# Two matmuls instead of three per block in the second stage, with a cross half that ScalarE copies and GpSimd adds

## The chip, the cores and the metric

One core of one Trainium2 chip. The metric is device time in microseconds of one launch, the median of several runs. A difference is told against the kernel before on the same chip.

## The reference

With x of 2048 x 512 and adj of 2048 x 2048, all float32, the reference reduces to:

```python
A = (adj + adj.T) * 0.5
A = A + eye(2048)
deg = A.sum(axis=1)
dinv = where(deg > 0, deg ** -0.5, 0)
z = (dinv[:, None] * A * dinv[None, :]) @ x     # normalised adjacency times x
y = adj @ z
out = layernorm(x + y)                          # over the 512 columns, eps 1e-5
```

So there are two products of 2048 x 2048 with 2048 x 512, the second of them with adj as it is, and then a layernorm by rows.

## The kernel before

Float32 accuracy comes from splitting each operand into a high part in the rounded format fp32r and a low part, the rest; three matmuls, high x high, high x low and low x high, make one product (`passes`). ScalarE writes high parts (an ACTIVATE Copy into an fp32r tile), VectorE writes low parts (raw minus high).

*Stage one* makes z. Row and column blocks of adj are loaded, transposed on TensorE, added, and summed into degrees while the first blocks are multiplied; then `multiply_rest` goes through the remaining eleven row panels (`REST`), 16 tiles of 3 matmuls 512 wide each. ScalarE's `rest_high` and VectorE's and GpSimd's `rest_low` make the parts of a panel two panels ahead. After each panel `z_after` scales it out of PSUM, GpSimd makes differences of quarters of z (`z_difference`), and both parts of them are kept: B11, T1 to T4, B21, B22. Each is a block of 128 rows by 512 columns, the 256 columns of the high part beside the 256 of the low part.

At the same time adj is read a second time, as "half panels" `h` of strips (`load_strips`, four DMAs by SyncE). VectorE transposes each (`turn`, two STREAM_TRANSPOSE, L998), and SyncE stores it to a scratch tensor in DRAM (`keep_turned`). SyncE's loop waits for turn h, issues the strips of h + 2, then the store of h. There are 32 half panels. `EARLY_TURNS`, two more turns and the list `HALVES` say how many are turned ahead of and beside each panel of stage one, in all `LATE`; the others are turned in stage two, one per tile, out of a single buffer (`strips_late`, `turned_late`).

*Stage two* makes adj @ z by a scheme with seven products instead of eight: for a pair of row blocks (i and i + 8) the four sides a11, a12, a21, a22, each 128 rows by 1024 columns of adj (turned, so that they are stationary), are combined to s1 = a21 + a22, s2 = s1 - a11, s4 = a12 - s2, s3 = a11 - a21, and each product is one side by one block of z. Such a pair is called a tile in the text; there are 8, with products s = 0 to 6 each, j = 7 i + s running over all 56 (`LAST`). A product is 8 blocks (c) of three matmuls 256 wide. `PRODUCTS` gives the order, `acc_x` (two banks, by tile), `acc_y` and `acc_z` are PSUM accumulators. acc_x goes through products 0, 2, 4 and 6 without a restart: after product 0 its sum belongs to one quarter of the output, after product 2 to another, and so on, so VectorE must have added each state to the output rows `xy` (preloaded with x) before TensorE goes on. The semaphores: `s_sum` counts sums of sides, `s_hi2` and `s_lo2` parts, `s_mm2` products done, `s_c` products added.

The engines run in their written order. ScalarE: `side_high(j)` (L832) into a ring of four buffers, for which product j - 4 must be done, and `normalise` of the tile before. VectorE, for each s of tile i: `add_product(i, s)` (L1106), at s = 3 one late turn, at s = 1 to 4 a sum of sides for tile i + 1 (`side_sum`, L1086), at s = 5 and 6 `statistics`, then `side_low(j + 4)` (L1093). GpSimd: two small operations and a power per row block (`rstd_of`). TensorE: `multiply2(i, s)` waits for `s_lo2` and for the adds named in `seen`. SyncE: the sides of tile i + 1, then stores of the tile before, the next x rows, the late half's store, the next late strips.

## Time and profile before

Three runs took 394.61, 395.06 (median) and 396.01 us. The profiled execution took 395.9 us; its span in the trace is 394.1 us.

| engine | busy us | share of the span | instructions |
|---|---|---|---|
| TensorE, matmuls | 380.3 | 97% | 2457 |
| TensorE, weight loads | 343.5 | 87% | 2457 |
| VectorE (DVE) | 311.8 | 79% | 514 |
| ScalarE (ACT) | 170.9 | 43% | 254 |
| GpSimd (POOL) | 120.0 | 30% | 162 |

DMA moved 80.15 MB at a mean of 203 GB/s. The chain of waits that ended last runs through TensorE for 73% of the span, VectorE for 11%, DMA for 6%, pure issue for 5%. Matmuls are pipelined and overlap, so a busy TensorE says only that it did not stop; how fast it goes is read from the distance between the starts of its matmuls. Stage two begins at 222.6 us and its last matmul starts at 388.4 us.

### The profile page before, as it was taken

To read this page: it belongs to the slowest core of one execution; us is meant where nothing else is said; L and a number is where in the kernel's file an instruction comes from. 1 tells how busy PE (TensorE), PEld (TensorE's weight loads), DVE (VectorE), ACT (ScalarE), POOL (GpSimd) and SP (SyncE) were. 2 spreads that over 40 slices of the span, in tenths; PEclk is the share of its full clock that TensorE was granted. 3 is DMA by queue.
4 is the path that set the end of the run, shared out by engine and by line. 5 is a ranking of instruction groups with operands and counts; after the bars stand their busy time and mean duration, and the time that the engine had idled before them with its cause. 6 is when DMAs were issued, how large, how long until landed. Compare 5 with 4: busy or idle time off the path is not lost.

```text
span 394.1 us, 6771 instructions
## 1 busy us (share of the span) xinstructions
PE 380.3 (97%) x2457; PEld 343.5 (87%) x2457; DVE 311.8 (79%) x514; ACT 170.9 (43%) x254; POOL 120.0 (30%) x162
## 2 busy tenths in 40 slices
PE   8989999999999999999999977999999999999994
PEld 7877887888888888888888877999999999999994
DVE  1677888887766779977765789998989999999744
ACT  1655445533344444534342442545363636354520
POOL 1155755632223245524221120404040404040301
PEclk9999999999999999999999999999999999999999
DMA  7999865467364776677777694859595769564001
GB/s 219 343 343 346 229 214 176 142 201 243 111 213 130 248 261 211 222 245 241 258 267 195 176 238 139 232 193 231 188 229 191 212 205 223 191 181 140 28 27 55
DMA packets 69009, 80.15 MB, mean 203 GB/s; under 512 B 6256, under 2 KB 55280, under 8 KB 68976
## 3 DMA queue, kind: packets, MB, share of 16 engines
q1 hardware_dynamic: 68976, 79.72, 67.0%
q8 instruction: 20, 0.33, 0.3%
q14 instruction: 13, 0.11, 0.1%
HBM read 58.72 MB, written 20.97 MB: 202 GB/s over the span
## 4 chain that ended last, share of the span: by engine, by line
PE 73%; DVE 11%; DMA 6%; issue 5%; SPq 3%; ACT 1%; POOL 0%; POOLq 0%; DVEq 0%; ACTq 0%
PE ps L567 21%; PE ps L569 21%; PE ps L568 21%; DMA turned_rows<-turned 5%; PE ps L603 4%; DVE turned L998 3%; PE ps L611 2%; PE ps L573 2%; SPq L400 2%; SPq L416 1%; DVE s L1086 1%; DMA a<-turned_rows 1%; DVE store_lo L968 1%; DVE store_lo L972 1%; PE ps L584 1%
## 5 line engine op out<-in xcount | busy, mean ns | idle before, releaser
L567 PE MATMUL ps<-store_lo,ring 128*128 128x256 f32 x328 | 93.0, 284 | 4.0 <-DVE xy L1106 4.0
L568 PE MATMUL ps<-store_lo,ring 128*128 128x256 f32 x328 | 92.8, 283 | 0.0
L567 PE MATMUL ps<-u_hi,w_hi 128*128 128x512 f32 x176 | 69.6, 396 | 0.0
L569 PE MATMUL ps<-u_hi,store_lo 128*128 128x512 f32 x176 | 68.5, 389 | 0.0
L568 PE MATMUL ps<-u_lo,w_hi 128*128 128x512 f32 x176 | 68.5, 389 | 0.0
L567 PEld LDWEIGHTS ps<-store_lo,ring 128*128 128x128 f32 x328 | 62.9, 192 | 4.6 <-DVE a_r L1093 2.9
L998 DVE STREAM_TRANSPOSE turned<-strips 128x512 f32<-128x512 f32 x52 | 52.3, 1087 | 17.2 <-DMA turned_rows<-turned 16.9
L568 PEld LDWEIGHTS ps<-store_lo,ring 128*128 128x128 f32 x328 | 63.0, 192 | 0.0
L554 POOL TENSOR_SCALAR minus_mean<-mean_var 128x1 f32<-128x1 f32 x14 | 15.5, 1106 | 108.6 <-DVE mean_var L1116 108.6
L832 ACT ACTIVATE ring<-s 128x1024 fp32r<-128x1024 f32 x24 | 25.5, 1061 | 47.3 <-PE ps L569 41.8
L832 ACT ACTIVATE ring<-a 128x1024 fp32r<-128x1024 f32 x32 | 33.6, 1055 | 25.5 <-PE ps L569 20.9
L569 PE MATMUL ps<-store_lo,a_r 128*128 128x256 f32 x152 | 43.0, 283 | 0.0
L569 PE MATMUL ps<-store_lo,s_r 128*128 128x256 f32 x152 | 43.0, 283 | 0.0
L787 ACT ACTIVATE w_hi<-store 128x512 fp32r<-128x512 f32 x40 | 22.2, 620 | 39.1 <-PE ps L569 32.0
L569 PEld LDWEIGHTS ps<-u_hi,store_lo 128*128 128x128 f32 x176 | 33.0, 188 | 7.0
L567 PEld LDWEIGHTS ps<-u_hi,w_hi 128*128 128x128 f32 x176 | 33.1, 188 | 6.5
L568 PEld LDWEIGHTS ps<-u_lo,w_hi 128*128 128x128 f32 x176 | 33.1, 188 | 6.3
L568 PE MATMUL ps<-z_early_r,ring 128*128 128x256 f32 x120 | 34.0, 283 | 0.0
L567 PE MATMUL ps<-z_early_r,ring 128*128 128x256 f32 x120 | 34.0, 283 | 0.0
L1106 DVE TENSOR_TENSOR xy<-ps,xy 128x256 f32<-128x256 f32 x56 | 23.5, 420 | 12.2 <-PE ps L569 12.1
L1093 DVE TENSOR_TENSOR a_r<-a,ring 128x1024 fp32r<-128x1024 f32 x24 | 29.4, 1223 | 4.3 <-ACT ring L832 3.4
L968 DVE TENSOR_TENSOR store_lo<-store,w_hi 128x512 fp32r<-128x512 f32 x31 | 24.9, 850 | 7.1 <-ACT w_hi L787 7.1
(124 smaller groups left out, 825.4 us busy)
## 6 DMA issues: line engine op xcount, KB each, us to landing
a<-turned_rows SPq DMA_DIRECT2D x128, 128.0 KB, 3.2
strips<-adj SPq DMA_DIRECT2D x104, 128.0 KB, 3.0
turned_rows<-turned SPq DMA_DIRECT2D x26, 512.0 KB, 3.6
u_x<-x SPq DMA_DIRECT2D x16, 256.0 KB, 4.4
xy<-x SPq DMA_DIRECT2D x16, 256.0 KB, 2.9
out<-xy SPq DMA_DIRECT2D x16, 256.0 KB, 3.6
lots_s<-adj SPq DMA_DIRECT2D x13, 256.0 KB, 4.4
strips_late<-adj SPq DMA_DIRECT2D x24, 128.0 KB, 3.2
```

Of the source, the lines that this page charges most:

```text
L400: sp.dma_start(strips_of(h)[S * s:S * s + S].rearrange("p u g c -> p u (g c)"), a_strips[m, e, s]).then_inc(s_strip[e], 16)
L554: nc.gpsimd.tensor_scalar(minus_mean[:, j:j + 1], mean_var[:, j, 0:1], -1.0, None, ALU.mult).then_inc(s_mean, 1)
L567: nc.tensor.matmul(out_, hi, mov_hi, start=first, stop=False, skip_group_check=onto)
L568: nc.tensor.matmul(out_, hi, mov_lo, start=False, stop=False, skip_group_check=onto)
L569: return nc.tensor.matmul(out_, lo, mov_hi, start=False, stop=last, skip_group_check=onto)
L603: last = nc.tensor.transpose(tp[bank_of(k, i)][:, b - b0], src[:, 0], ident[:])
L787: nc.scalar.activation(hi_of(n)[:, CB * c:CB * c + CB], store[:, CB * c:CB * c + CB, REST[n] - 1], ACT.Copy).then_inc(s_hi, 1)
L832: nc.scalar.activation(ring[j % RING], raw_of(j), ACT.Copy).then_inc(s_hi2, 1)
L968: nc.vector.tensor_tensor(store_lo[:, tiles, REST[n] - 1], store[:, tiles, REST[n] - 1], hi_of(n)[:, tiles], ALU.subtract).then_inc(s_lo, 1)
L998: nc.vector.transpose(turned_of(h)[:, :, g].rearrange("p t (q u) -> p u t q", u=NS), strips_of(h)[:, :, g].rearrange("p u (t b) -> p u t b ...
L1093: nc.vector.tensor_tensor(low_of(j), raw_of(j), ring[j % RING], ALU.subtract).then_inc(s_lo2, 1)
L1106: nc.vector.tensor_tensor(y, acc, y, ALU.add).then_inc(s_c, 1)
```

## The change

Each block of a product is two matmuls: the high side times high and low block of z together, 512 wide, into a whole bank (`z_both`), and the low side times the high block, 256 wide, into the bank's first half. The first half then holds high x high and low x high, the second half, the cross half, high x low. VectorE adds the first half to the output rows as before. ScalarE copies the cross half to one of four buffers (`keep_cross`), after VectorE's add (`s_c`), and signals `s_cp`; GpSimd adds the copy to the same rows (`add_cross`) and signals `s_cx`. TensorE waits for `s_c` and `s_cp` before it goes on in an accumulator, VectorE waits for `s_cx` where its add falls on the same quarter, and ahead of statistics. The very last product has three matmuls 256 wide.

The order of products becomes a11, a12, s2, s1, s3, s4, a22: a12 needs no sum. s3 is made by GpSimd (`third_sum`, after the cross add of s = 2 of the tile before). VectorE's late turn moves from s = 3 to s = 5, the sums are at s = 1 to 3, the statistics of the first row block stand at s = 6 and those of the second at s = 0 of the next tile, both behind `side_low`. ScalarE's `normalise` moves to j % 7 = 5 and 6.

In stage one, from half panel 3 on (`FIRST_TURNS`) ScalarE issues the stores (`keep_some`) and waits for the turn in its own queue. LATE is 27, with 3 halves instead of 2 beside one panel, so five are late. SyncE's loop in stage two asks for the sides of tile i + 1 first, then stores the late half turned in the tile before and loads the next late strips.

```diff
-    HALVES = [2, 3, 2, 2, 2, 3, 3, 3, 1]
-    LATE = 26
-
-    PRODUCTS = [("a11", B11), ("s1", T1), ("s2", T2), ("s4", B22), ("s3", T3), ("a12", B21), ("a22", T4)]
+    HALVES = [2, 3, 2, 2, 3, 3, 3, 3, 1]
+    FIRST_TURNS = 3
+    LATE = 27
+
+    PRODUCTS = [("a11", B11), ("a12", B21), ("s2", T2), ("s1", T1), ("s3", T3), ("s4", B22), ("a22", T4)]
     RING = 4
...
+        a12_lo_first = at("a12_lo_first", [P, HK, P], F32R, w_hi_at + SLOT)[:]
...
+        cross = at("cross", [P, 4, H], F32, zs_at)
...
+
+        def z_both(c, b):
+
+            if c < ON_FLY and b in (B11, B21, B22):
+                return z_early_r[:, Z_PLACE[c], (B11, B21, B22).index(b)]
+            if c < ON_FLY:
+                p, q = REST[c], b - T1
+            elif b in (T2, T3, T4):
+                p, q = KK[c] + HK, b - T2
+            else:
+                p, q = KK[c], (B11, T1, B21, B22).index(b)
+            return store_lo[:, CB * q:CB * q + CB, p - 1]
...
-        acc_x = [ps[:, 0, 0:H], ps[:, 1, 0:H]]
-        acc_y, acc_z = ps[:, 2, 0:H], ps[:, 3, 0:H]
+        acc_x = [ps[:, 0], ps[:, 1]]
+        acc_y, acc_z = ps[:, 2], ps[:, 3]
...
-        SUMS = ["s1", "s2", "s4", "s3"]
+        SUMS = ["s1", "s2", "s4"]
...
         def low_of(j):
             i, (name, _) = j // 7, PRODUCTS[j % 7]
+            if j == 1:
+                return a12_lo_first
             return side_r[i % 2]["a11_lo" if name == "a11" else name]
...
+        PLACES = ((0, 0), (0, 0), (0, 1), (1, 1), (1, 1), (0, 1), (1, 0))
...
-                done = {"a11": 1, "a12": 6, "a21": 5, "a22": 7}[name]
+                done = {"a11": 1, "a12": 2, "a21": 5, "a22": 7}[name]
                 if i >= 2:
                     sp.wait_ge(s_mm2, 7 * (i - 2) + done)
-                    if name in ("a11", "a22"):
-                        sp.wait_ge(s_sum, 4 * (i - 2) + 4)
+                    if name == "a11":
+                        sp.wait_ge(s_s3, i - 1)
...
-                keep_turned(h)
+                if h < FIRST_TURNS:
+                    keep_turned(h)
...
-            load_strips(LATE)
             for i in range(PAIRS):
                 if i + 1 < PAIRS:
                     for e in range(2):
-                        if 2 * i + 4 > LATE // 2:
+                        if 2 * i + 4 > LATE // 2 and i >= 5:
                             sp.wait_ge(s_kept[e], 16 * (2 * i + 4))
                     for name in ("a21", "a22", "a11", "a12"):
                         load_side(i + 1, name)
+                if LATE < LATE + i <= 2 * NB:
+                    keep_turned(LATE + i - 1)
+                if LATE + i < 2 * NB:
+                    load_strips(LATE + i)
                 if i >= 1:
                     for r in range(2):
                         store_out(i - 1, r)
                 if i + 1 < PAIRS:
                     load_x(i + 1)
-                if LATE + i < 2 * NB:
-                    keep_turned(LATE + i)
-                if LATE + i + 1 < 2 * NB:
-                    load_strips(LATE + i + 1)
...
+            def third_sum(i):
+                f = side_f[i % 2]
+                pool.wait_ge(s_sum, 3 * i + 2)
+                nc.gpsimd.tensor_tensor(f["s3"], f["a11"], f["a21"], ALU.subtract).then_inc(s_s3, 1)
...
+                if n == len(REST) - 1:
+                    third_sum(0)
...
-            for q in range(2 * PAIRS):
-                rstd_of(q)
+            def add_cross(i, s):
+                e, j = i % 2, 7 * i + s
+                r, h = PLACES[s]
+                kept = LAST - 3 if j == LAST - 1 else j
+                pool.wait_ge(s_cp, kept + 1)
+                pool.wait_ge(s_c, kept + 1)
+                pool.wait_ge(s_x2[e], 32 * (i // 2 + 1))
+                y = xy[e][:, r, h * H:h * H + H]
+                nc.gpsimd.tensor_tensor(y, cross[:, kept % 4], y, ALU.add).then_inc(s_cx, 1)
+
+            for i in range(PAIRS):
+                add_cross(i, 0)
+                if i > 0:
+                    rstd_of(2 * i - 1)
+                for s in range(1, 3):
+                    add_cross(i, s)
+                if i + 1 < PAIRS:
+                    third_sum(i + 1)
+                for s in (3, 4, 5, 6) if i < PAIRS - 1 else (3, 4, 6, 5):
+                    add_cross(i, s)
+                rstd_of(2 * i)
+            rstd_of(2 * PAIRS - 1)
...
-                acc = (acc_x[i % 2], acc_z, acc_x[i % 2], acc_z, acc_x[i % 2], acc_y, acc_x[i % 2])[s]
-                seen = (7 * (i - 1), 7 * (i - 1) + 4, 7 * i + 1, 7 * i + 2, 7 * i + 3, 7 * (i - 1) + 6, 7 * i + 5)[s]
+                acc = (acc_x[i % 2], acc_y, acc_x[i % 2], acc_z, acc_x[i % 2], acc_z, acc_x[i % 2])[s]
+                seen = (7 * (i - 1), 7 * (i - 1) + 2, 7 * i + 1, 7 * (i - 1) + 6, 7 * i + 3, 7 * i + 4, 7 * i + 5)[s]
                 pe.wait_ge(s_lo2, j + 1)
                 if seen > 0:
                     pe.wait_ge(s_c, seen)
+                    pe.wait_ge(s_cp, seen)
                 hi, lo = ring[j % RING], low_of(j)
+                onto = s in (2, 4, 5, 6)
                 for c in range(HK):
                     if i == 0 and c == HK - 1:
                         pe.wait_ge(s_zl, 4 * c + (1 if b == B11 else 2 if b == T1 else 3 if b in (B21, B22) else 4))
-                    last = passes(acc, hi[:, KK[c]], lo[:, KK[c]], z_part(c, b, 1, 0)[:, 0], z_part(c, b, 1, 1)[:, 0],
-                                  s in (0, 1, 5) and c == 0, c == HK - 1, s in (2, 3, 4, 6))
+                    if j == LAST - 1:
+                        last = passes(acc[:, 0:H], hi[:, KK[c]], lo[:, KK[c]], z_part(c, b, 1, 0)[:, 0],
+                                      z_part(c, b, 1, 1)[:, 0], False, c == HK - 1, True)
+                        continue
+                    if c > 0:
+                        nc.tensor.matmul(acc[:, 0:H], lo[:, KK[c]], z_part(c, b, 1, 0)[:, 0], start=False, stop=False,
+                                         skip_group_check=True)
+                    last = nc.tensor.matmul(acc, hi[:, KK[c]], z_both(c, b), start=not onto and c == 0,
+                                            stop=c == HK - 1, skip_group_check=onto)
+                    if c == 0:
+                        nc.tensor.matmul(acc[:, 0:H], lo[:, KK[c]], z_part(c, b, 1, 0)[:, 0], start=False, stop=False,
+                                         skip_group_check=True)
                 last.then_inc(s_mm2, 1)
...
+            keeps = list(range(FIRST_TURNS, LATE))
+
+            def keep_some(n):
+                for _ in range(n):
+                    h = keeps.pop(0)
+                    act.wait_ge(s_turn, 2 * h + 2)
+                    act.dma_start(scratch[TURNED[h // 2], h % 2],
+                                  turned[h % 2].rearrange("p t g c -> p t (g c)")).then_inc(s_kept[h % 2], 16)
...
                 if name in SUMS:
-                    act.wait_ge(s_sum, 4 * i + SUMS.index(name) + 1)
+                    act.wait_ge(s_sum, 3 * i + SUMS.index(name) + 1)
+                elif name == "s3":
+                    act.wait_ge(s_s3, i + 1)
                 else:
...
+            def keep_cross(i, s):
+                j = 7 * i + s
+                if j >= 4:
+                    act.wait_ge(s_cx, j - 3)
+                elif j == 0:
+                    act.wait_ge(s_zd, 4 * HK - 1)
+                elif j == 2:
+                    act.wait_ge(s_zd, 4 * HK)
+                    act.wait_ge(s_zl, 4 * HK - 1)
+                act.wait_ge(s_c, j + 1)
+                acc = (acc_x[i % 2], acc_y, acc_x[i % 2], acc_z, acc_x[i % 2], acc_z, acc_x[i % 2])[s]
+                nc.scalar.activation(cross[:, j % 4], acc[:, H:D], ACT.Copy).then_inc(s_cp, 1)
...
             act.wait_ge(s_dhalf, 1)
+            keep_some(1)
             rest_high(2)
-            z_after(0)
-            rest_high(3)
-            z_after(1)
-            for n in range(2, len(REST) - 2):
-                rest_high(n + 2)
+            keep_some(1)
+            for n in range(len(REST) - 2):
+                if n >= 2:
+                    rest_high(n + 2)
+                keep_some(1)
                 z_after(n)
+                if n == 0:
+                    rest_high(3)
+                keep_some(HALVES[n] - 1)
             z_after(len(REST) - 2)
             side_high(0)
             side_high(1)
-            side_high(2)
             act.wait_ge(s_mm, len(REST))
             z_made(HK - 1, NB - 1 - G, z_bot, s_zb)
             act.wait_ge(s_zb, HK)
             z_high(HK - 1, B21, 2, blocks(z_bot, 2))
+            side_high(2)
             side_high(3)
+            keep_cross(0, 0)
             act.wait_ge(s_zd, 4 * HK)
             z_high(HK - 1, T2, 3, z_part(HK - 1, T2, 3, 1, False))
             for j in range(RING, LAST):
                 side_high(j)
-                if j % 7 == 3 and j > 7:
+                if j > RING:
+                    keep_cross((j - RING) // 7, (j - RING) % 7)
+                if j % 7 == 5 and j > 7:
                     normalise(2 * (j // 7) - 2)
-                if j % 7 == 4 and j > 7:
+                if j % 7 == 6 and j > 7:
                     normalise(2 * (j // 7) - 1)
+            for s in range(3, 6):
+                keep_cross(PAIRS - 1, s)
...
-                        dve.wait_ge(s_mm2, 7 * (i - 2) + 2)
+                        dve.wait_ge(s_mm2, 7 * (i - 2) + 4)
...
-                elif name == "s4":
+                else:
                     dve.wait_ge(s_raw["a12"][e], loaded)
                     if i >= 2:
                         dve.wait_ge(s_mm2, 7 * (i - 2) + 4)
                     a, b, op = f["a12"], f["s2"], ALU.subtract
-                else:
-                    a, b, op = f["a11"], f["a21"], ALU.subtract
                 if n > 0:
-                    dve.wait_ge(s_sum, 4 * i + n)
+                    dve.wait_ge(s_sum, 3 * i + n)
...
-                r, h = ((0, 0), (1, 1), (0, 1), (0, 1), (1, 1), (0, 0), (1, 0))[s]
-                acc = (acc_x[e], acc_z, acc_x[e], acc_z, acc_x[e], acc_y, acc_x[e])[s]
+                r, h = PLACES[s]
+                acc = (acc_x[e], acc_y, acc_x[e], acc_z, acc_x[e], acc_z, acc_x[e])[s]
                 if s == 0:
                     dve.wait_ge(s_x2[e], 32 * (i // 2 + 1))
-                before = {3: 3, 4: 2, 5: 1}.get(s)
+                before = {1: 1, 4: 4, 5: 3}.get(s)
                 if before:
-                    dve.wait_ge(s_c, 7 * i + before)
+                    dve.wait_ge(s_cx, 7 * i + before)
+                if j == LAST - 1:
+                    dve.wait_ge(s_cx, LAST - 1)
                 dve.wait_ge(s_mm2, j + 1)
                 y = xy[e][:, r, h * H:h * H + H]
-                nc.vector.tensor_tensor(y, acc, y, ALU.add).then_inc(s_c, 1)
+                nc.vector.tensor_tensor(y, acc[:, 0:H], y, ALU.add).then_inc(s_c, 1)

             def statistics(q):
                 i, r = q // 2, q % 2
                 dve.wait_ge(s_c, 7 * i + (6 if r == 0 else 7))
+                dve.wait_ge(s_cx, 7 * i + (7 if r == 1 or i == PAIRS - 1 else 6))
...
             side_low(0)
             side_sum(0, 1)
+            dve.wait_ge(s_mm, len(REST))
             side_low(1)
+            dve.wait_ge(s_zh, 4 * HK - 1)
+            z_low(HK - 1, B21, 2, blocks(z_bot, 2))
             side_sum(0, 2)
             side_low(2)
-            dve.wait_ge(s_zh, 4 * HK - 1)
-            z_low(HK - 1, B21, 2, blocks(z_bot, 2))
             add_product(0, 0)
+            dve.wait_ge(s_zh, 4 * HK)
+            z_low(HK - 1, T2, 3, z_part(HK - 1, T2, 3, 1, False))
             side_low(3)
             add_product(0, 1)
-            dve.wait_ge(s_zh, 4 * HK)
-            z_low(HK - 1, T2, 3, z_part(HK - 1, T2, 3, 1, False))
-            side_sum(0, 3)
+            add_product(0, 2)
             for i in range(PAIRS):
                 for s in range(7):
-                    if 7 * i + s >= 2:
+                    if 7 * i + s >= 3:
                         add_product(i, s)
-                    if s == 3 and turns:
+                    if s == 5 and turns:
+                        if i == 0:
+                            dve.wait_ge(s_mm2, 2)
                         turn_some(1)
-                    if 1 <= s <= 4 and i + 1 < PAIRS:
+                    if 1 <= s <= 3 and i + 1 < PAIRS:
                         side_sum(i + 1, s - 1)
-                    if s >= 5:
+                    side_low(7 * i + s + RING)
+                    if i == PAIRS - 1 and s >= 5:
                         statistics(2 * i + s - 5)
-                    side_low(7 * i + s + RING)
+                    elif i < PAIRS - 1 and s == 6:
+                        statistics(2 * i)
+                    if i > 0 and s == 0:
+                        statistics(2 * i - 1)
                     if i == PAIRS - 1 and s >= 5:
                         normalise(2 * i + s - 5)
```

## Rows read from the trace of the kernel before

**Rows 1.** Busy time by stretch: stretch, its length, busy us (instructions), clock, DMA, GB/s.

```profile
157.00:212.00 55.00, 55.00 (x245) 45.53 (x244) 42.36 (x53) 21.23 (x39) 17.59 (x17) 1.00 0.71 239
...
300.00:386.00 86.00, 86.00 (x719) 86.00 (x718) 72.19 (x94) 39.63 (x44) 18.09 (x24) 1.00 0.53 154
```

**Rows 2.** TensorE's timeline in both stages: start us, duration us, line, operation, tiles.

```profile
104.25 0.39 PE L567 MATMUL ps<-u_hi,lots_r 128*128 128x512 f32 x1
...
105.84 0.39 PE L568 MATMUL ps<-u_lo,lots_r 128*128 128x512 f32 x1
...
260.03 0.28 PE L567 MATMUL ps<-store_lo,ring 128*128 128x256 f32 x1
...
262.91 0.28 PE L567 MATMUL ps<-z_early_r,ring 128*128 128x256 f32 x1
```

**Rows 3.** Timeline of DVE and ACT in tile 4, around a late turn.

```profile
320.04 2.08 DVE L998 STREAM_TRANSPOSE turned_late<-strips_late 128x512 f32<-128x512 f32 x2
321.96 1.21 DVE L1086 TENSOR_TENSOR s<-a,s 128x1024 f32<-128x1024 f32 x1
...
322.51 1.06 ACT L832 ACTIVATE ring<-s 128x1024 fp32r<-128x1024 f32 x1 [1.82 <-PE ps L569]
...
323.10 1.20 DVE L1093 TENSOR_TENSOR a_lo_r<-a,ring 128x1024 fp32r<-128x1024 f32 x1
324.22 0.41 DVE L1106 TENSOR_TENSOR xy<-ps,xy 128x256 f32<-128x256 f32 x1
324.56 1.20 DVE L1086 TENSOR_TENSOR a<-a,a 128x1024 f32<-128x1024 f32 x1
```

**Rows 4.** Waits of TensorE: who for whom, us together, times, longest.

```profile
PE ps L567 <- DVE xy L1106: 4.0, 3, 2.7
```

**Rows 5.** Groups by line and shape: count | busy us, mean ns | idle before.

```profile
L968 DVE TENSOR_TENSOR store_lo<-store,w_hi 128x512 fp32r<-128x512 f32 x31 | 24.9, 850 | 7.1 <-ACT w_hi L787 7.1
...
L489 POOL TENSOR_TENSOR col_acc<-col_acc,store 128x1024 f32<-128x1024 f32 x1 | 2.4, 2385 | 2.6 <-DVE u_lo L959 2.6
...
L968 DVE TENSOR_TENSOR store_lo<-store,w_next 128x512 fp32r<-128x512 f32 x3 | 1.9, 684 | 0.0
...
L745 ACT ACTIVATE store<-ps 128x256 f32<-128x256 f32 x3 | 1.1, 377 | 1.2 <-PE ps L611 1.2
```

**Rows 6.** Timeline of DVE, POOL and SyncE's queue where DVE and POOL overlap.

```profile
38.36 2.11 POOL L489 TENSOR_TENSOR col_acc<-col_acc,store 128x896 f32<-128x896 f32 x1 [1.83 <-DVE u_lo L959]
...
39.74 1.28 DVE L926 TENSOR_TENSOR col_acc<-col_acc,lots_s 128x512 f32<-128x512 f32 x1
...
158.45 0.59 SPq L406 DMA_DIRECT2D turned_rows<-turned  x1
...
204.68 0.74 POOL L518 TENSOR_TENSOR store<-store,z_top 128x256 f32<-128x256 f32 x1
...
225.31 1.76 DVE L1093 TENSOR_TENSOR s_r<-s,ring 128x1024 fp32r<-128x1024 f32 x1
...
226.06 1.60 POOL L518 TENSOR_TENSOR store<-store,z_top 128x256 f32<-128x256 f32 x1
...
227.74 1.06 POOL L518 TENSOR_TENSOR store<-z_bot,store 128x256 f32<-128x256 f32 x1
228.13 0.41 DVE L1106 TENSOR_TENSOR xy<-ps,xy 128x256 f32<-128x256 f32 x1
```

**Rows 7.** Timeline of DVE at the end of the kernel.

```profile
386.40 0.69 DVE L1111 BATCH_NORM_STATS2 stats<-xy 128x6 f32<-128x512 f32 x1
387.23 0.18 DVE L1116 BATCH_NORM_AGGREGATE mean_var<-stats 128x2 f32<-128x6 f32 x1
...
388.26 0.55 DVE L1126 TENSOR_SCALAR xy<-xy,mean_var,rstd 128x512 f32<-128x512 f32 x1 [0.66 <-POOL rstd L559]
388.75 0.42 DVE L1106 TENSOR_TENSOR xy<-ps,xy 128x256 f32<-128x256 f32 x1
```

3 lines of the change are left out of this document (added).

## The prediction

> **What bounds the kernel now.** The first view to read is the table of busy time by stretch. From 300 to 386 us of the span TensorE is busy in all 86 of 86 us at the full granted clock of 1.00 (2.4 GHz), VectorE (DVE) in 72.2, ScalarE (ACT) in 39.6, GpSimd (Pool) in 18.1 [rows 1]. So the second stage, some 166 us of the 394, is set by how densely matmuls follow each other, and DVE at 84% is next in line. The second view is TensorE's timeline: 24 steps between matmuls 256 wide take 2.88 us, 0.120 each, seven steps between those 512 wide take 1.59, 0.227 each [rows 2]. A tile of seven products is 7 x 24 x 0.120 = 20.16 us. The third view, one tile on DVE and ACT, shows how late DVE is. ACT starts on a finished product at once (322.51), DVE's add of the same product starts at 324.22, 1.7 us later, because the late half panel's two transposes (1.92 us from start to start) and two other operations are queued ahead of it [rows 3]. That add matters: products 2, 4 and 6 of a tile pile up in one accumulator, so TensorE may not start on the next of them before DVE has read the last. TensorE waited three times for exactly this, with DVE's add as releaser, 4.0 us together and 2.7 at the longest [rows 4]; all three lie in the first tile, where DVE is latest. From tile 1 on, no wait.
>
> **The change, part by part.** *Two matmuls a tile.* Three passes of 256 cost 0.360 us; 512 + 256 cost 0.227 + 0.120 = 0.347. Eight blocks make a product 2.78 us where it was 2.88, a tile 19.43 where it was 20.16; over 55 products the most that can come of it is 5.7 us. The columns are the same 768: what is saved is one of three weight changes. Were nothing saved there, 5.7 us would be missing.
>
> *What comes in for it.* Each product leaves a cross half in PSUM. ACT copies it: 128x256 out of PSUM, 0.38 us [rows 5]. Pool adds it: 128x256 with two inputs in SBUF, 0.74 us alone [rows 6]. Pool also takes over the third sum, 128x1024, for which the accumulation of that size took 2.39 us [rows 5]; it leaves DVE, where it was 1.13 us from start to start [rows 3]. ACT's busy time, 39.6/86 of a tile or 9.3 us, becomes 9.3 + 7 x 0.38 = 12; Pool's, 4.2, becomes 4.2 + 7 x 0.74 + 2.4 = 11.8. Both have room as a sum. DVE without disturbance: ten operations with two SBUF inputs at 1.13, seven adds at 0.34, two statistics at 0.69 + 0.18 [rows 7], in all 15.4 us a tile, and 17.3 with transposes, against 19.43.
>
> *What that ignores.* DVE and Pool hold each other up. At 38.36 Pool begins a 2.11 us addition; DVE's 512-wide addition, issued at 39.74, takes 1.28 us and ends 0.55 us after Pool's, while its kind alone takes 0.68 [rows 5, 6]. Near 226 DVE's 1.21 becomes 1.76 and Pool's 0.74 becomes 1.60, just after it 1.06: each waits until the other's instruction is through. DVE's add out of PSUM is left alone (0.41 beside a Pool operation) [rows 6]. So a cross add that meets DVE's two-input work costs DVE up to 0.55 us, and the third sum up to 2.2 (2.39 less about 0.19 of lead-in, that being what 0.74 leaves beside 0.55).
>
> The Trainium skill, page "SBUF — State Buffer", section "Who interferes with whom", says in my words that a DVE instruction with two SBUF inputs and a GpSimd instruction that reads SBUF exclude each other, and that whichever is first keeps the shared ports for its whole length. Read as plain sharing instead, DVE's subtractions being a quarter longer on average (850 against 684 ns) would put the add of product 4 at 1.9 us late and the tile near 19.7; by the rule it is 3.0 us late and the tile 20.9. The pair at 38.36 behaves as the rule says.
>
> *One tile, walked.* The durations are those above: 1.13 for a sum or low part, 0.34 for an add from start to start, 0.55 and 2.2 for Pool's hold of the ports; a low part cannot begin before ACT's high part (1.06 [rows 3]) is through. Let E0 to E6 be the ends of a tile's products, 2.78 apart, E0 = 0. Statistics of the tile before end on DVE near 3.2; the add of product 1 waits for Pool's cross add of product 0 and starts at 3.3 (0.5 after E1). Then come a sum and a low part, 1.13 each, with 0.3 of waiting for Pool: the add of product 2 starts at 6.05. Its sum waits 0.2 for the cross add of product 1 and ends at 7.7; the cross add of product 2 has been waiting and takes the ports for 0.55; the low part ends at 9.25. Now the add of product 3 runs, and the third sum, queued since 8.3, takes the ports from 9.25 to 11.45. DVE's third own sum stands behind it until 12.55, the cross add of product 3 takes 0.55, the low part ends at 14.1. So the add of product 4 starts at 14.1, that is E4 + 3.0, and ends at 14.5; ACT's copy behind it (0.38 and two handovers of about 0.1) lets TensorE start product 6 at 15.1. It could have started at 13.7. The stall is 1.4 us, the tile 19.43 + 1.4 + 0.07 for the restart = 20.9, where it was 20.16. In tiles 1 to 4 the transposes, now behind the add of product 5, carry some 0.2 us into the next tile: 21.1. Bounds of the stall: 0 if Pool's operations fall into DVE's gaps, 2.1 if Pool's small operations before them run late by another 1 us.
>
> *Raw products first.* a12 needs no sum, so product 1 waits for a load alone, and the sum s1 is due two products later. That takes DVE work from ahead of product 1, but in tile 0 TensorE's stalls are DVE's lateness with adds [rows 4], and to these come the port waits, the wait for ACT's copies and a third sum in the middle. By the same walk products 2, 5 and 6 of tile 0 wait some 2.1, 2.6 and 2.1 us, with the 0.7 gained by the matmuls some 1.2 us over before. Bounds: all 4.0 us of waits and 0.7 gained, or 3 lost.
>
> *ScalarE's stores, one more half turned early, sides before late halves.* SP spent 0.59 us on a store's issue [rows 6] and puts it behind the next strips' four issues; from ACT it goes out as soon as the turn ends. TensorE is busy in 55 of the 55 us from 157 to 212 [rows 1], so the start of stage two is set by its last panel: I take 0. ACT now stands in its queue until a turn ends; behind it are the high parts of a panel two panels ahead (10.9 us each), which covers it. Without that cover a late turn would cost its excess, up to 3 us. The reordered SP loop asks for sides before late halves: 0, with sides no longer behind a turn.
>
> *The last tile and the end.* Tile 7 has no sums to make: six products at 0.104 less, -0.6. At the end the first row's last statistics now wait for copy and cross add after the add of product 5: 0.38 + 0.74 and three handovers, some 1.3 us. Before, DVE went from that row's scaling at 388.26 straight into the last add at 388.75 [rows 7], so the delay passes to the end: +1.3.
>
> Sum: tiles 1 to 4, 4 x 0.94 = +3.8; tiles 5 and 6, 2 x 0.74 = +1.5; tile 0, +1.2; tile 7, -0.6; end, +1.3: +7.2. The profiled execution took 395.9 us (span 394.1 and 1.8 around it); it becomes 403.1. The three runs have their median at 395.06, 0.84 lower, so 402.
>
> **Rivals.** *The other side: TensorE stays the bound.* Place: products 2 to 4 of each tile. Price: tiles 1 to 6 gain 0.73 each (-4.4), tile 7 -0.6, tile 0 about -2.5, the end +1.3: -6.2, 389. It decides from the point where the add of product 4 is at most 1.6 us late (2.78 less 0.42 for the add, 0.38 for the copy and some 0.4 for handovers and the matmuls still under way). For it: by sums no engine is full, DVE idles after products 4, 6 and 0, and before the change an add as late as 1.7 us cost nothing. Against: the third sum cannot start before DVE's second sum, so it lands just ahead of that add.
> *Half and half.* The stall is 0.7 us a tile, as much as the matmuls give: tiles 0 to 6 as before, -0.6 and +1.3: 395.8.
> *More than that.* ACT, waiting for a turn, holds up a panel, or DVE, 17.3 + 4 us in tiles with transposes, sets the pace: another 4 to 8 us, 406 to 410.
>
> **How the numbers follow.** The walk's case, 397 to 407, has 0.57; TensorE-bound, 386 to 393, 0.25; half and half, 393 to 397, 0.12, split 0.04, 0.05 and 0.03 over faster, same and slower; worse than 407, 0.06. A measurement of this kernel can tell about 0.3%, 1.2 us, from no change. Faster 0.25 + 0.04 = 0.29, same 0.05, slower 0.57 + 0.03 + 0.06 = 0.66. The range 388 to 407 leaves out the worst case and the lowest part of the TensorE-bound one; the likeliest case alone has 397 to 407.
>
> **What would show it.** The step from one product to the next at 2.78 us where TensorE does not stop; a stall of 1 to 2 us before product 6 of every tile from 1 to 6, released by ACT's copy; DVE's third own sum at about 2 to 3 us instead of 1.2; Pool's cross adds between 0.74 and 1.9; tiles of 20.9 to 21.1 us; 6.7 us instead of 5.4 from the last matmul to the end of the span. I am wrong if TensorE runs through tiles 1 to 6 without stalls, if DVE's two-input operations stay at 1.2 us beside Pool's, or if stage two starts more than 1 us away from 222.6.

## The result, and the profile after

The changed kernel takes 422.84 us (421.51 to 425.39), against 395.32 for the kernel before: 1.070 times as long, with an interval of 1.068 to 1.073. The forecast was 402, with 388 to 407 around it. The direction is right, the size is not: 21 us more than the forecast, and 18 more than the 403.1 that it gave for a profiled execution. The profiled execution took 421.5 us, its span is 419.7.

The page of the changed kernel: the busy line, the clock row, and groups (count | busy us, mean ns | idle before and what ended it).

```profile
PE 387.1 (92%) x2017; PEld 326.4 (78%) x2017; DVE 327.2 (78%) x506; ACT 188.9 (45%) x309; POOL 216.5 (52%) x226
...
PEclk9999999999999999999998898999999989989898
...
L597 POOL TENSOR_TENSOR xy<-cross,xy 128x256 f32<-128x256 f32 x56 | 70.2, 1258 | 42.1 <-ACT cross L916 42.1
...
L553 POOL TENSOR_TENSOR a<-a,a 128x1024 f32<-128x1024 f32 x8 | 27.0, 3372 | 12.0 <-DVE s L1177 12.0
```

TensorE is busy for 387 us although it issues 440 matmuls fewer (2017 against 2457). The clock row has slices below 9, all in the second stage; before, the granted clock was 1.00 up to the last matmul. Pool's two new kinds of work cost 1.26 and 3.37 us each, where 0.74 and 2.39 are their lengths alone [rows 5, 6].

Busy time by stretch, columns as in [rows 1] (stretch, its length, busy us of PE, PEld, DVE, ACT and POOL, clock, DMA, GB/s):

```profile
157.00:212.00 55.00, 54.84 (x243) 45.08 (x241) 42.92 (x51) 20.30 (x36) 15.44 (x15) 1.00 0.74 240
...
226.68:248.00 21.32, 17.28 (x80) 14.53 (x80) 18.50 (x17) 10.14 (x15) 11.72 (x8) 0.85 0.63 144
...
291.90:313.80 21.90, 19.85 (x114) 17.08 (x113) 20.48 (x24) 12.36 (x19) 17.16 (x15) 1.00 0.71 193
...
300.00:386.00 86.00, 79.80 (x437) 68.77 (x436) 76.31 (x86) 47.46 (x69) 66.46 (x55) 0.96 0.62 172
...
359.00:382.50 23.50, 21.42 (x115) 18.40 (x114) 18.96 (x22) 12.28 (x19) 18.12 (x15) 0.93 0.52 136
```

The row from 300 to 386 answers to that of [rows 1]: TensorE, full before, now stands still for 6.2 of 86 us, and the clock is 0.96. The rows of single tiles part the two: at 291.90 a tile of 21.90 us has 2.05 us without a matmul and the full clock; at 359.00 the pause is 2.08, but the tile is 1.6 longer, at a clock of 0.93. Pool is busy in 17 of 22 us.

Waits (who for whom: us together, times, longest):

```profile
PE ps L780 <- ACT cross L916: 18.1, 9, 2.2
...
DVE turned L1091 <- DMA strips<-adj: 15.5, 11, 4.4
...
DVE xy L1199 <- POOL xy L597: 4.9, 11, 0.6
```

The first line answers to [rows 4]: nine waits instead of three, 18.1 us instead of 4.0, and the releaser is ACT's copy. Which operation was late ahead of it, the timeline of one tile shows, around its product 6 (start us, duration us):

```profile
289.59 1.77 DVE L1184 TENSOR_TENSOR a_r<-a,ring 128x1024 fp32r<-128x1024 f32 x1
290.24 1.72 POOL L597 TENSOR_TENSOR xy<-cross,xy 128x256 f32<-128x256 f32 x1
...
291.28 0.41 DVE L1199 TENSOR_TENSOR xy<-ps,xy 128x256 f32<-128x256 f32 x1
291.61 1.42 DVE L1177 TENSOR_TENSOR s<-a,s 128x1024 f32<-128x1024 f32 x1
...
291.91 3.39 POOL L553 TENSOR_TENSOR a<-a,a 128x1024 f32<-128x1024 f32 x1
...
292.96 3.42 DVE L1184 TENSOR_TENSOR a_lo_r<-a,ring 128x1024 fp32r<-128x1024 f32 x1
...
295.25 1.71 POOL L597 TENSOR_TENSOR xy<-cross,xy 128x256 f32<-128x256 f32 x1
...
295.60 0.40 PE L780 MATMUL ps<-store_lo,ring 128*128 128x512 f32 x1
...
297.00 0.42 DVE L1199 TENSOR_TENSOR xy<-ps,xy 128x256 f32<-128x256 f32 x1 [0.62 <-POOL xy L597]
...
297.52 0.38 ACT L916 ACTIVATE cross<-ps 128x256 f32<-128x256 f32 x1 [3.24 <-DVE xy L1199]
...
298.05 0.47 PE L780 MATMUL ps<-store_lo,ring 128*128 128x512 f32 x1 [2.05 <-ACT cross L916]
```

Read it from its last line up. Product 6 starts at 298.05, after ACT's copy of product 4 (297.52), after DVE's add of it (297.00), after Pool's cross add of product 3 (295.25), which the add must not overtake. That cross add and DVE's low part (292.96, 3.42 us where the same kind takes 1.22 alone) are held back by Pool's third sum, and the third sum itself, issued at 291.91, stands until DVE's sum, issued 0.3 us earlier, is through. Each instruction ends just after the other engine's does.

The Trainium skill, page "SBUF — State Buffer", section "Who interferes with whom", calls this an exclusive lock for the length of an instruction; the trace agrees: 3.42 us less 1.22 is 2.2 us of standing still, the hold that the forecast had taken.

From trace to trace, the 25.6 us of the span come from three places. Stage two starts 4.1 us later (226.68, was 222.57). From its first to its last matmul it takes 185.96 us instead of 165.86. From there to the end it is 7.04 instead of 5.68.

### The profile page after: what moved, and what is told of

The parts are those of the page before. It is cut to its first block and busy times, and to the rows that moved or that the text cites. A ratio compares the mean times of both kernels' runs of the same rounds, so it can differ in the third digit from the quotient of the medians.

```text
span 419.7 us, 6122 instructions
## 1 busy us (share of the span) xinstructions
PE 387.1 (92%) x2017; PEld 326.4 (78%) x2017; DVE 327.2 (78%) x506; ACT 188.9 (45%) x309; POOL 216.5 (52%) x226
## 5 line engine op out<-in xcount | busy, mean ns | idle before, releaser
L780 PE MATMUL ps<-store_lo,ring 128*128 128x512 f32 x320 | 119.7, 416 | 16.1 <-ACT cross L916 16.1
L597 POOL TENSOR_TENSOR xy<-cross,xy 128x256 f32<-128x256 f32 x56 | 70.2, 1258 | 42.1 <-ACT cross L916 42.1
L780 PEld LDWEIGHTS ps<-store_lo,ring 128*128 128x128 f32 x320 | 62.0, 199 | 31.3 <-issue 13.7
L1091 DVE STREAM_TRANSPOSE turned<-strips 128x512 f32<-128x512 f32 x54 | 54.0, 1079 | 15.5 <-DMA strips<-adj 15.5
L780 PE MATMUL ps<-z_early_r,ring 128*128 128x512 f32 x120 | 45.6, 406 | 4.6 <-DVE a_lo_r L1184 2.6
L916 ACT ACTIVATE cross<-ps 128x256 f32<-128x256 f32 x55 | 20.8, 378 | 40.3 <-DVE xy L1199 38.7
L778 PE MATMUL ps<-store_lo,s_r 128*128 128x256 f32 x136 | 38.7, 284 | 0.0
L778 PE MATMUL ps<-store_lo,a_r 128*128 128x256 f32 x126 | 37.9, 301 | 0.0
L847 ACT ACTIVATE w_hi<-store 128x512 fp32r<-128x512 f32 x40 | 22.2, 619 | 30.3 <-DVE turned L1091 23.3
L553 POOL TENSOR_TENSOR a<-a,a 128x1024 f32<-128x1024 f32 x8 | 27.0, 3372 | 12.0 <-DVE s L1177 12.0
L510 POOL TENSOR_TENSOR col_acc<-col_acc,store 128x128 f32<-128x128 f32 (+8 forms) x19 | 20.5, 1078 | 23.3 <-DVE u_lo L1052 18.0
L1184 DVE TENSOR_TENSOR s_r<-s,ring 128x1024 fp32r<-128x1024 f32 x24 | 30.1, 1253 | 3.0 <-ACT ring L903 3.0
```

The source lines that it names most:

```text
L553: nc.gpsimd.tensor_tensor(f["s3"], f["a11"], f["a21"], ALU.subtract).then_inc(s_s3, 1)
L597: nc.gpsimd.tensor_tensor(y, cross[:, kept % 4], y, ALU.add).then_inc(s_cx, 1)
L778: nc.tensor.matmul(acc[:, 0:H], lo[:, KK[c]], z_part(c, b, 1, 0)[:, 0], start=False, stop=False, skip_group_check=True)
L780: last = nc.tensor.matmul(acc, hi[:, KK[c]], z_both(c, b), start=not onto and c == 0, stop=c == HK - 1, skip_group_check=onto)
L847: nc.scalar.activation(hi_of(n)[:, CB * c:CB * c + CB], store[:, CB * c:CB * c + CB, REST[n] - 1], ACT.Copy).then_inc(s_hi, 1)
L1091: nc.vector.transpose(turned_of(h)[:, :, g].rearrange("p t (q u) -> p u t q", u=NS), strips_of(h)[:, :, g].rearrange("p u (t b) -> p u t b ...
```

## The experiments

Times are medians, ratios are against the kernel before. Where the changed kernel is the base, a gain is counted from its 422.84.

**Third sum back on DVE.** The added function is the old subtraction, issued at the end of step 4.

```diff
-                if i + 1 < PAIRS:
-                    third_sum(i + 1)
...
+                    if s == 4 and i + 1 < PAIRS:
+                        third_sum_here(i + 1)
```

> The third sum goes back from Pool to DVE, at s = 4; all else as in the changed kernel (422.84 us). Theory A (Pool's third sum, which holds the ports some 3 us, puts DVE's add of product 4 late): the pause before product 6 goes from 2.2 us to under 0.5 in tiles 1 to 6, with it the half-clock stretches of tiles 1 and 4 to 6; tiles come to 19.5 to 20.2 us, the kernel to 398 to 403. Rival B (the seven cross adds and DVE's load as a whole make the pause): DVE has 1.13 us a tile more, the pauses stay at 1 to 2.5 us, 413 to 425.

406.33 us, ratio 1.028 (1.026 to 1.031): 16.5 us less, between the ranges of the two theories. The pause before product 6 is down to some 0.5 us, and after tile 0 no stretch falls below the full clock: the half clock costs 1.3 us in stage two, where it costs 9.2 in the changed kernel, so about half of the gain is clock. A tile now looks like this:

```profile
289.60:310.66 21.06, 20.39 (x114) 17.14 (x114) 20.26 (x25) 12.23 (x19) 13.42 (x14) 1.00 0.72 200
```

DVE is busy in 20.3 of 21.06 us: it sets the pace, and TensorE stops three times for 0.3 to 0.5 us. With Pool's cross adds alone, a tile with a turn thus takes 20.9 to 21.1 us, where it was 20.16 before the change.

**No cross adds.** Pool's 56 additions become fills of one column; the output lacks the cross halves.

```diff
-                nc.gpsimd.tensor_tensor(y, cross[:, kept % 4], y, ALU.add).then_inc(s_cx, 1)
+                nc.gpsimd.memset(spare[:, j:j + 1], 0.0).then_inc(s_cx, 1)
```

> Pool's cross adds become a fill of one column each (the output then lacks the cross halves); the third sum stays on Pool. Theory A (the third sum alone, ahead of the add of product 4, makes TensorE pause): a pause of 0.3 to 1 us before product 6 of tiles 1 to 6, smaller than 2.2 because DVE comes to it earlier; no half clock there; 401 to 407. Rival B (cross adds and third sum only together): no pause over 0.2 us, 397 to 401. Rival C (the third sum alone costs all of it): pauses of 1.8 us and more, 412 to 423.

401.16 us, ratio 1.014 (1.012 to 1.016): 21.7 less, with the third sum still on Pool. One tile, and its timeline on Pool and DVE:

```profile
310.80:330.58 19.78, 19.78 (x114) 17.07 (x113) 19.19 (x24) 12.21 (x19) 8.66 (x14) 1.00 0.75 208
...
284.16 3.33 POOL L554 TENSOR_TENSOR a<-a,a 128x1024 f32<-128x1024 f32 x1 [0.31 <-DVE s L1178]
...
285.51 3.06 DVE L1178 TENSOR_TENSOR s<-a,s 128x1024 f32<-128x1024 f32 x1
...
289.63 0.41 DVE L1200 TENSOR_TENSOR xy<-ps,xy 128x256 f32<-128x256 f32 x1
```

The third sum still holds DVE up, for some 1.8 us (3.06 against 1.22), yet TensorE pauses for 0.1 us a tile. It is issued as soon as its operand is made, ahead of DVE's third sum, and the add of product 4 follows 1.85 us after its product's end (289.63; the first matmul of product 6 shows the end of product 5 at 290.56, a product is 2.78). In the changed kernel Pool's queue is still at the cross adds of products 1 and 2 then, the third sum comes behind DVE's third sum, and the add is 3.95 late (297.00 by the same count). Neither of Pool's two new tasks has the price of the two together: pauses of 0.1 with the third sum alone, 0.3 to 0.5 three times a tile with the cross adds alone, 2.2 in a row with both.

**Neither: no cross adds, third sum on DVE.** Both edits above.

> As the run before, and the third sum on DVE, so that Pool reads nothing big in stage two (the output lacks the cross halves). Theory A (what is left with the third sum on DVE, 3 pauses of 0.3 to 0.5 us in each of tiles 1 to 5, is Pool's cross adds holding the ports): all of them go, tiles are 19.4 to 19.5 us, which is what two matmuls give at most; 397 to 400 against 406.3 with the cross adds. Rival B (DVE's own load makes those pauses): they stay at 0.2 to 0.5 us, 403 to 406.

397.89 us, ratio 1.007 (1.005 to 1.008). No pause in tiles 1 to 7:

```profile
319.43:338.86 19.43, 19.43 (x113) 16.94 (x112) 18.50 (x25) 11.95 (x18) 5.28 (x14) 1.00 0.75 204
```

The row has the length of the forecast's tile, 19.43; from the start of one tile to the next it is 19.56 to 19.60 us here, because a matmul 512 wide and one 256 wide in turn take 0.350 us and not 0.227 + 0.120. Still this is not below the kernel before: stage two is 3.6 us shorter than there (162.2 against 165.9), but begins 4.1 later (226.70) and has 0.7 more behind its last matmul. So even with the cross halves left out altogether and the third sum back on DVE, the rest of the change gains nothing.

**Cross halves by DVE.** No copies, no Pool adds; DVE adds both halves from PSUM and makes the third sum.

```diff
+                nc.vector.tensor_tensor(y, both, y, ALU.add).then_inc(s_cx, 1)
+                dve.wait_ge(s_cx, j + 1)
                 nc.vector.tensor_tensor(y, acc[:, 0:H], y, ALU.add).then_inc(s_c, 1)
```

> No copies by ScalarE and no cross adds by Pool: DVE adds both halves out of PSUM, one after the other, and makes the third sum. Theory A (DVE's time is what counts): two dependent adds are 0.45 us a product more on DVE, 19.7 us a tile and 21.6 with transposes; tiles 1 to 5 some 21.5 us, 404 to 409, close to the 406.3 with Pool's cross adds. Rival B (only the held ports count, DVE's own work has room): tiles of 19.5 us, 397 to 401.

408.48 us, ratio 1.033 (1.031 to 1.035). With Pool out of the way, tiles 1 to 5 take 21.6 to 21.8 us each:

```profile
311.80:333.60 21.80, 20.60 (x114) 17.09 (x113) 21.29 (x32) 10.10 (x12) 2.03 (x6) 1.00 0.73 193
```

DVE is busy in 21.3 of them. The work that came in does not fit on DVE; on Pool it fits by its sum, but not by when it meets DVE.

**Filled pauses.** Nine matmuls whose result nobody uses stand ahead of product 6's wait in tiles 1 to 6 (9 x 0.227 = 2.0 us).

```diff
+                if i > 0 and s == 6 and j < LAST - 1:
+                    for _ in range(9):
+                        nc.tensor.matmul(csum, hi[:, KK[0]], z_both(0, b), start=True, stop=True)
                 if seen > 0:
```

> Nine matmuls 512 wide into an unused bank (9 x 0.227 = 2.04 us) stand ahead of TensorE's wait for product 6 in tiles 1 to 6; their result is not used, and the wait itself ends no earlier. Theory C (the granted clock falls to half because TensorE paused): TensorE's pause there shrinks to some 0.2 us, the clock stays at 1.00 in tiles 1 to 6, four half-clock stretches of 3.4 us (1.7 lost in each) go: 415 to 417. Rival D (the clock falls for another reason, such as the mixture of wide and narrow matmuls): same stretches, 421 to 425.

415.85 us, ratio 1.055 (1.050 to 1.059): 7.0 less, with more work. What it removes is the fallen clock. In the changed kernel this is how it looks, behind the pause of tile 6 (TensorE's timeline, then busy time by stretch):

```profile
386.25 0.40 PE L780 MATMUL ps<-store_lo,ring 128*128 128x512 f32 x1
388.72 0.47 PE L780 MATMUL ps<-store_lo,ring 128*128 128x512 f32 x1 [2.08 <-ACT cross L916]
...
390.61 0.63 PE L780 MATMUL ps<-store_lo,ring 128*128 128x512 f32 x1
391.04 0.41 PE L778 MATMUL ps<-store_lo,a_r 128*128 128x256 f32 x1
391.25 0.63 PE L780 MATMUL ps<-store_lo,ring 128*128 128x512 f32 x1
...
388.72:390.00 1.28, 1.28 (x8) 1.15 (x9) 1.28 (x3) 1.15 (x2) 1.11 (x1) 0.97 0.00 0
390.00:393.50 3.50, 3.50 (x14) 2.93 (x13) 1.22 (x2) 0.36 (x2) 1.37 (x1) 0.52 0.00 0
393.50:396.00 2.50, 2.50 (x17) 2.21 (x16) 1.83 (x3) 1.03 (x2) 1.39 (x1) 1.00 0.01 3
```

TensorE stands from 386.5 to 388.7, runs at full speed to about 390, then through the row of 3.5 us at 0.52, the lower of the two levels (1.2 GHz): a matmul of 512 starts 0.43 us before the next, not 0.227. Stage two of the changed kernel has six such stretches, each with a pause of over 2 us ahead of it, three in tile 0 (the expected texts count the last of these as tile 1's) and one each in tiles 4, 5 and 6; by the spacing of matmuls they cost 9.2 us together. With the pauses filled, the tiles stay at 21.9 us and at the full clock:

```profile
335.70:357.60 21.90, 21.85 (x123) 18.66 (x122) 20.44 (x24) 12.33 (x19) 17.18 (x15) 1.00 0.59 169
```

The wait on DVE and Pool lasts as long as ever; only the matmuls behind it are no longer slow. In tiles 1 to 6 this shows that the pauses bring the clock down: the mixture of wide and narrow matmuls is the same, and no stretch is left there. From the start of tile 1 to the last matmul stage two is 4.4 us shorter. Not all of the 7.0 us is this: tile 0, where nothing was filled, is 1.9 us shorter as well, with one stretch instead of three, which the edit does not explain.

**Low part of a11 first.** DVE makes it ahead of the first sum, which waits for the load of a22.

```diff
-            side_sum(0, 0)
             dve.wait_ge(s_u8, 1)
             side_low(0)
+            side_sum(0, 0)
```

> In the prologue of stage two DVE makes the low part of a11 for product 0 ahead of the first sum, which waits for a22. Theory E (TensorE's 2.8 us before product 0 is DVE standing at the sum that waits for a22's load): stage two starts at some 224.0 instead of 226.7 and the half clock behind that pause is gone; if this is kept, 417.5 to 420. Rival F (product 2 waits for sums that the same load releases, and gives it back): stage two starts at 224.0, but the pause before product 2 grows by 2 to 4 us: 421 to 424.

418.97 us, ratio 1.060 (1.057 to 1.063): 3.9 less. Stage two begins at 224.23 instead of 226.68. In the changed kernel the place reads so:

```profile
223.70 0.39 PE L617 MATMUL ps<-u_hi,store_lo 128*128 128x512 f32 x1
...
224.17 1.23 DVE L1177 TENSOR_TENSOR s<-a,a 128x1024 f32<-128x1024 f32 x1 [4.04 <-DMA a<-turned_rows]
...
225.32 1.22 DVE L1184 TENSOR_TENSOR a_lo_r<-a,ring 128x1024 fp32r<-128x1024 f32 x1
...
226.68 0.77 PE L780 MATMUL ps<-z_early_r,ring 128*128 128x512 f32 x1 [2.60 <-DVE a_lo_r L1184]
```

Product 0 needs the low part (225.32), which stands behind a sum that product 0 does not need, and that one waits 4 us for a load. But the start that this run gains is handed back at once. Product 1, which did not wait before, now waits for its own low part:

```profile
PE ps L780 <- DVE a_lo_first L1184: 3.2, 1, 3.2
```

Product 2 then starts at 235.78, where it started at 235.96 in the changed kernel. So the rival is right that the start is given back, though at product 1 and not at product 2, and the time lies in the other theory's range. What stays of the gain comes behind that, in tile 0: one stretch at half clock fewer, and 0.6 us of waiting before product 6 instead of 2.2.

**Stores by SyncE.** Every half panel turned early is stored by SyncE, as before.

```diff
-    FIRST_TURNS = 3
     LATE = 27
+    FIRST_TURNS = LATE
```

> SyncE issues all stores of turned halves again, as before the change; 27 halves are still turned ahead of stage two. Theory G (the 27th half makes the turns end 4 us later, ScalarE's stores gain little): last turn near 212.5, stage two near 227, 421 to 425. Rival H (ScalarE, standing in its queue for turns, delays stage one and the turns): the two pauses of TensorE at 201 and 212 (1.1 us) go, the start of stage two falls back to 223 to 225, 418 to 421.

421.23 us, ratio 1.066 (1.064 to 1.068): 1.6 less, where the changed kernel's own executions differ by up to 3.9 us. Stage two begins at 226.45, the last turn ends at 212.0, and at 212.3 with ScalarE's stores; in the kernel before, with one half fewer, it ends at 208.3 (the last turn of the kernel before, then of the changed one):

```profile
206.29 2.03 DVE L998 STREAM_TRANSPOSE turned<-strips 128x512 f32<-128x512 f32 x2 [2.00 <-DMA turned_rows<-turned]
...
210.27 2.00 DVE L1091 STREAM_TRANSPOSE turned<-strips 128x512 f32<-128x512 f32 x2 [2.13 <-DMA strips<-adj]
```

So the late start is not ScalarE's doing, and its stores gain nothing: what DVE's turns waited for stores, 16.9 us before, they now wait for strips, 15.5.

**26 halves turned early again.**

```diff
-    HALVES = [2, 3, 2, 2, 3, 3, 3, 3, 1]
-    LATE = 27
+    HALVES = [2, 3, 2, 2, 2, 3, 3, 3, 1]
+    LATE = 26
...
+                if LATE + i == 2 * NB:
+                    keep_turned(LATE + i - 1)
```

> The changed kernel with 26 halves turned ahead of stage two, as before the change, six late ones; ScalarE's stores, Pool's work and all else as changed. Theory A (the 27th half ends the turns 4 us later, and product 0 waits for the loads behind them): turns end near 208, stage two starts at 222.4 to 223.5 instead of 226.7; pauses of tiles 1 to 6 and their half clock stay, one more tile with a late turn; 417 to 420. Rival B (the start hangs on the new order of the prologue): start still at 226 to 227, 421 to 425.

The median of four executions is 416.93 us, 5.9 less; they spread from 412.16, with a mean granted clock of 0.985, to 418.56, with 0.976. The ratio is that of the three shorter ones, 1.048 (1.041 to 1.055). The last turn ends at 207.5, stage two begins at 223.54, 3.1 us earlier. The tiles' pauses stay, 1.8 to 2.3 us each, and in tile 6 one of 2.8 is new, before product 4.

**26 halves and the third sum on DVE**, the edits of the one before and of the first together:

```diff
+    LATE = 26
...
+                    if s == 4 and i + 1 < PAIRS:
+                        third_sum_here(i + 1)
```

> Third sum on DVE and 26 halves turned ahead, together. If the two effects add (16.5 us and the 3 to 4 of the start): 402 to 404, with one more tile at 21 us because of the sixth late turn. If the start is given back at product 2: 405 to 407.

408.78 us, ratio 1.031 (1.027 to 1.036), where the third sum on DVE alone gave 406.33; neither expected range has it. Stage two begins at 223.34, 2.7 us earlier than there, but in tile 6 this comes:

```profile
366.51 0.40 PE L778 MATMUL ps<-store_lo,ring 128*128 128x512 f32 x1
...
367.25 1.23 DVE L1175 TENSOR_TENSOR s<-a,a 128x1024 f32<-128x1024 f32 x1 [3.78 <-DMA a<-turned_rows]
...
370.57 0.47 PE L778 MATMUL ps<-store_lo,ring 128*128 128x512 f32 x1 [3.65 <-ACT cross L914]
```

The last tile's sides are asked for only after the sixth late half is stored, DVE's sum waits for them, and TensorE for DVE; a stretch at half clock follows. So a 27th half costs 3 us at the start and saves about 5 at the end (this pause and the stretch behind it, an estimate from this trace): the gains of the two edits do not add.

**The new order of products alone**, in the kernel before:

```diff
-    PRODUCTS = [("a11", B11), ("s1", T1), ("s2", T2), ("s4", B22), ("s3", T3), ("a12", B21), ("a22", T4)]
+    PRODUCTS = [("a11", B11), ("a12", B21), ("s2", T2), ("s1", T1), ("s3", T3), ("s4", B22), ("a22", T4)]
```

> The kernel before with the new order of products alone (a11, a12, s2, s1, s3, s4, a22), three matmuls a block, no cross half, third sum on DVE, 26 halves turned early. Theory A (raw products first take DVE work from ahead of the first products): the three waits of tile 0 for DVE's adds, 4.0 us, fall to 0.5 to 2.5 us: 392 to 394.5 against 395.2. Rival B (DVE has the same work in tile 0, the waits move): 394.5 to 397.

396.53 us, ratio 1.002 (1.000 to 1.004). The waits of tile 0 stand elsewhere (1.0, 2.7 and 0.2 us, where they were 0.4, 2.9 and 1.3), and at the end of the 2.7 us, 0.6 us ahead of TensorE's restart, the granted clock goes to half, from 237.4 to 240.8. It need not be this edit's doing: of the 17 executions of the kernel before that stand beside the next run, 11 have a mean clock of 0.989 to 0.993, where the profiled one has 0.999.

**The sides ahead of the late halves alone**, in the kernel before, with the late turn at step 5 and six late halves:

```diff
                         load_side(i + 1, name)
+                if LATE < LATE + i < 2 * NB:
+                    keep_turned(LATE + i - 1)
+                if LATE + i < 2 * NB:
+                    load_strips(LATE + i)
...
-                    if s == 3 and turns:
+                    if s == 5 and turns:
```

> The kernel before with SyncE's new order in stage two (sides of the next tile ahead of the late half's store and strips) and the late turn at s = 5 instead of s = 3; six late halves as before, the last one stored ahead of the last sides. Theory A (the turn in tile 0 makes the add of product 4 late): the 1.3 us pause at 243 goes, 393.3 to 394.5 against 395.5. Rival B (the pause is worked off elsewhere, or sides of the last tile come late): 395 to 397.

396.59 us, ratio 1.001 (0.999 to 1.004). The pause at 243 us is gone; two of 0.5 us in tile 6 (the last sides again) stand against it. Behind the pause of 2.9 us, which stays, the clock is at half from 236.9 to 240.3. The two of its executions with a mean clock of 0.999 took 394.29 and 394.76, the others, at 0.991 to 0.995, 395.6 and more. Neither of the two orders, without the rest, pays.

## Why the prediction missed

Its sum was +7.2 us on the profiled execution; measured were +25.6. The 18.4 between them, step by step:

| step | forecast | measured |
|---|---|---|
| start of stage two | 0 | +4.1 |
| matmuls of stage two at full clock | -5.7 | -4.7 |
| TensorE's pauses in tile 0 | 6.8 | 7.0 |
| TensorE's pauses in tiles 1 to 6, together | 9.6 | 13.4 |
| loss to the half clock in stage two | not in the sum | 9.2 |
| behind the last matmul | +1.3 | +1.4 |

The forecast's 9.6 is six times 1.4 and 0.07, and four times the 0.2 carried over from a late turn. A pause is counted from the starts of matmuls, with the restart of about 0.08 us behind it. The kernel before has 4.7 us of pauses in stage two, which go off the sum of the pauses in both columns. (With them the forecast's own terms make +7.3: the +1.2 of tile 0 comes out at 1.4, and with the 4.0 us of [rows 4] it would be 2.1.) The half clock's loss is worked out from the spacing of matmuls in the six stretches (0.427 against 0.227, and 0.213 against 0.120).

**Right.** The direction, and the kind and place of the wait: one pause before product 6 in every tile from 1 to 6, released by ACT's copy, because DVE's work ahead of the add of product 4 stands behind Pool's third sum. The hold is 2.2 us as taken. Pool's cross adds are between 0.73 and 1.73, where 0.74 to 1.9 was said. The end is 1.4 us longer because DVE's last statistics wait for Pool's cross add:

```profile
411.15 0.73 POOL L597 TENSOR_TENSOR xy<-cross,xy 128x256 f32<-128x256 f32 x1 [1.34 <-ACT cross L916]
...
411.98 0.69 DVE L1205 BATCH_NORM_STATS2 stats<-xy 128x6 f32<-128x512 f32 x1 [1.39 <-POOL xy L597]
...
414.31 0.42 DVE L1199 TENSOR_TENSOR xy<-ps,xy 128x256 f32<-128x256 f32 x1
```

These answer to [rows 7]: the last add starts 1.67 us after the last matmul's start (412.64), where it was 0.32.

**Wrong: the clock had no term.** This is the largest part. The sum priced a pause by its own length, and the trace before does show a pause of 2.9 us with the clock at 1.00 behind it (the pause, then busy time by stretch):

```profile
237.38 0.35 PE L567 MATMUL ps<-store_lo,ring 128*128 128x256 f32 x1 [2.71 <-DVE xy L1106]
...
237.30:243.00 5.70, 5.62 (x47) 5.65 (x48) 5.70 (x7) 1.06 (x1) 0.00 (x0) 1.00 0.09 35
```

But one execution is no rule: in the two runs that alter only an order of the kernel before, the pause at the same place (2.7 and 2.9 us) is followed by half clock. In the changed kernel, of ten pauses of more than 1.7 us from 223.7 on, six cost 1.2 to 1.6 us again; the unused matmuls show it for tiles 1 to 6. The Trainium skill, page "TensorE: Matmul & The Clock Gate", Part 1, says that a gate lets through half of the clock's pulses or all, by how busy TensorE has been, and that the moment of the change varies from run to run. The traces agree: of the six pauses of tiles 1 to 6 (1.8 us in tile 1, 2.2 in the others) those of tiles 4, 5 and 6 have half clock behind them and the other three the full clock, and in the run with the low part first it is tiles 3, 5 and 6.

**Wrong: the start of stage two, "I take 0".** The reason given, a TensorE busy from 157 to 212 [rows 1], held for that stretch (54.84 of 55 us in the row of after); the loss comes behind it. A 27th half ends the turns 4 us later, and the low parts of the last panels, the stores and the sides behind them follow: the last matmul of stage one starts at 223.70 instead of 222.35, and product 0 comes 2.98 us after it instead of 0.22. The run with 26 halves starts at 223.54, which shows that 3.1 of the 4.1 us are this half's; how the remaining microsecond comes about was not told apart. The low part made first brings the start forward by 2.45 us, but product 2 by only 0.2. The prediction named a start more than 1 us away from 222.6 as a sign of being wrong, and it came. That ACT's stores gain time was not counted on and is not seen.

**Mis-sized: the pause before product 6.** 1.4 us in the walk, 2.2 measured on average, and 2.1 was its upper bound, stated for the case in which Pool's operations run late. That case came: the two small operations ahead of the cross adds take 1.27 and 1.41 us, where 0.21 and 0.55 are their lengths alone. The walk's own durations, added up, also put the add of product 4 at 14.5 and not at 14.1, some 0.45 of the missing 0.8 us. The members of the walk are right, their order is not. In the walk the third sum takes the ports beside the add of product 3, with DVE's third sum behind it. In the trace Pool is still waiting with the cross add before, so that DVE's third sum goes first, then the third sum, the low part, the next cross add, and only then the add of product 4, at 3.95 instead of 3.0 us after its product. So DVE's third own sum, which was to take 2 to 3 us, takes 1.42, and the low part behind it 3.42. In the run without cross adds the third sum goes first, and the add is 1.85 late; but that run lacks the cross adds' own holds too, so what the order alone costs is not shown. The tiles take 21.4 to 21.9 us at full clock and 23.3 to 23.4 with a stretch at half clock, where 20.9 to 21.1 was said.

**Mis-sized: two matmuls a block.** The sum put 0.227 + 0.120 us for them, each read where its width stands alone. In turn they take 0.350 (the run with neither), and products start 2.78 and 2.82 us apart: 4.7 us are gained over stage two and not 5.7.

Of the rivals, "half and half" and the gain of 6 us fell with the first pause. The worst case, 406 to 410, named ACT waiting for a turn or DVE's pace; it was the nearest in time, and neither of its two causes is what happened.

## What to carry to other kernels

Work that moves to an idle engine is priced by when it holds what it shares with the busy one, not by its share of the span: here the third sum alone cost 0.2 us a tile, the cross adds alone 1.4, and the two together 2.3, all against the 19.6 with neither. A pause of the engine that sets the pace may also be paid for a second time, in its clock, so a forecast that contains new pauses needs a second figure for that. And a step that is moved into a stretch that looks full has to be followed to the first instruction behind the stretch.

## What the runs showed of the hardware

A pause of 2.9 us in the kernel before leaves the clock at 1.00 in one trace, and pauses of 2.7 and 2.9 at the same place are followed by half clock in two others. In the changed kernel pauses of 2.2 us are followed in three of five tiles by a stretch at half clock like the one shown, which begins 0.3 to 1.2 us after TensorE has restarted. Pool's records hold its waiting for DVE: the third sum reads 3.37 us on average, of which 1.0 is DVE's sum ahead of it, and small operations of Pool are stretched likewise (one of 128x1 from 0.21 us to 1.27).
